# First cross-attention of a six-layer perceiver block: scores and value products by whole batches instead of half batches

## The chip, the cores and the metric

The kernel runs on one core of one Trainium2 chip. The metric is the device time of one execution in microseconds (us), the median of several runs. The three runs of the kernel before took 3551.56, 3556.49 and 3561.77 us, so the median is 3556.49 us.

## What is computed

Six residual layers follow each other: a cross-attention, a self-attention and a mixture of experts, then the same three kinds again. The change touches the first layer alone. There `x` has 128 batches of 32 rows and 128 columns, and every batch has its own context of 257 rows:

```python
qkv = (x @ qkv_w.T).reshape(B, N, 3, H, D).transpose(2, 0, 3, 1, 4)   # H=16 heads, D=8
q, kx, vx = (qkv[0], qkv[1], qkv[2])
q = rmsnorm(q, q_norm_w)
kx = rmsnorm(kx, k_norm_w)
kv = (context @ kv_y_w.T).reshape(B, M, 2, H, D).transpose(2, 0, 3, 1, 4)
ky, vy = (kv[0], kv[1])
ky = rmsnorm(ky, k_norm_w)
k = jnp.concatenate([kx, ky], axis=2)      # 257 + 32 = 289 keys
v = jnp.concatenate([vx, vy], axis=2)
attn = jax.nn.softmax(jnp.einsum('bhnd,bhmd->bhnm', q, k) * scale, axis=-1)
out = jnp.einsum('bhnm,bhmd->bhnd', attn, v).transpose(0, 2, 1, 3).reshape(B, N, C)
return out @ proj_w.T + proj_b             # added to x; its input is layernorm(x)
```

## The kernel before

`cross_attention_one` (lines 785 to 1448) works in 32 tiles; a tile is 128 rows of `x`, that is 4 batches. The 16 heads form 4 groups of 4 heads, and a group fills 32 partitions. A **unit** is half a batch, two of its four groups, so a tile has 8 units. Each engine has its own program, written out by hand: a `start`, a function `tile(t, s)` that lists the engine's steps for one tile, called twice in a loop body, and a `finish`. An engine runs its list strictly in order; between engines, semaphores say what is ready.

For every unit TensorE (PE) multiplies keys with widened queries (`scores`, L888: one product for each of two groups, 32 rows each, 289 columns) into two of the four banks of `ps_s`. VectorE (DVE) takes the maxima (`maximum`, L1275), ScalarE (ACT) the exponentials (`exp`, L1114), PE transposes the first 256 columns of each (`turn`, L902), DVE copies them out of PSUM (`keep_pT`, L1282), and PE multiplies them with the values (`mix`, L916). The units alternate between the two halves of `ps_s`.

The keys of a batch are made beside this, one batch or so ahead: `keys` (PE, L939, into `ps_x`), their squares (ACT, L1120), the sums of squares over each head (`key_sums`, PE, L946, into `ps_y`), logarithm and root (ACT, L1124 and L1127), the normalized keys (`norm_k`, DVE, L1289, into `kT`). The values of the batch (`values`, PE, L951) use `ps_y` after the sums and are copied out by ACT (L1134). Once a tile there are more steps: LayerNorm of the next tile's rows (ACT L112 and L114, DVE L1303), its transpose (`turn_x`, L957), own queries and keys (`own_qk`, L961), sums of their squares (`own_sums`, L966), own values (`own_values`, PE L969, DVE L1325 and L1328); and for the tile before: `turn_own` (L924), `mix_own` (L932), the mask of each head's own part (`keep_own_head`, DVE L1356), the shares 1/sum spread over the columns (DVE L1335 to L1348), their `gather` (L978), `combine` (DVE L1370 to L1376), `project` (L984) and the bias (L1382). What sets the order around the change is these hand-written lists: before, PE's list goes unit by unit,

```python
scores(t, s, 3)
values(t, s, 2)
mix(t, s, 1)
turn(t, s, 2)
```

so that some other product stands between any two steps of the same unit.

Of the kernel before, what the change touches and what calls it, by code (L numbers as in the profile page):

```python
# [784 lines left out]
def cross_attention_one(nc, sh, d):  # L785

# [22 lines left out]
    def col(k):  # L809
        return cols[:, COLS.index(k):COLS.index(k) + 1]  # L810

    S = signals(nc, "x", f"k_made:{BT} k_squared:{BT} kss:{BT} k_log:{BT} k_root:{BT} k:{BT} v_made:{BT} v:{BT} "
                f"kx_in:{BT} scored:{UN} maxed:{UN} exped:{UN} kept:{UN} turned:{UN} pT:{UN} mixed:{UN} "
                "stats mean log rstd normed xT_turned xT qk_made qk_squared qk_kept qkss qk_log qk_root qn kn "
                "q_wide own_made vx vl px_turned pxT mixed_all inv maskinv last_scaled spread masked summed "
                "o_made o_parts oT projected with_bias done")
    ctx_in = [Signal(nc.alloc_semaphore(name=f"x_ctx_in{s}"), 16) for s in range(2)]
    with ExitStack() as ctx:
# [5 lines left out]
        v = sb("v", 2, MC, D)  # L824
        stats, mean, rstd, logv = sb("stats", 6), sb("mean", 2), sb("rstd", 1), sb("logv", 1)
        xn, xT = sb("xn", D), sb("xT", D)
        qk, qk2, qklog, qkroot, qn, kn = sb("qk", 2 * P), sb("qk2", 2 * P), sb("qklog", 2 * P), sb("qkroot", 2 * P), sb("qn", P), sb("kn", 2, P)
# [7 lines left out]
        om, own, summed = sb("om", 2, BT, G, HG, HD), sb("own", BT, HG, N), sb("summed", BT, N)  # L835
        oT, y = sb("oT", 3, BT, N), sb("y", D)
        ps_s = ctx.enter_context(nc.psum_tensor("x_ps_s", [P, 4, WIDE], FP32))
# [6 lines left out]
        def run(eng, tile, start, finish):  # L844

            start()
            tile(0, 0, prev=False)
            tile(1, 1)
# [3 lines left out]
            tile(TILES - 2, 0)  # L852
            tile(TILES - 1, 1, nxt=False)
            finish()

# [20 lines left out]
        def _(pe):  # L876
            def scores(t, s, u):
                b, p = divmod(u, 2)
                pe.wait_ge(S["k"].sem, S["k"].upto(t, b + 1))
                pe.wait_ge(S["kx_in"].sem, S["kx_in"].upto(t, b + 1))  # L880
                if S["exped"].given(t, u - 1):
                    pe.wait_ge(S["exped"].sem, S["exped"].upto(t, u - 1))
                if u == 0:
# [22 lines left out]
            def mix(t, s, u):  # L906
                b, p = divmod(u, 2)
                pe.wait_ge(S["pT"].sem, S["pT"].upto(t, u + 1))
                pe.wait_ge(S["v"].sem, S["v"].upto(t, b + 1))
                if u == 0:  # L910
                    if S["masked"].given(t - 1):
                        pe.wait_ge(S["masked"].sem, S["masked"].upto(t - 1))
                for c in range(MC):
                    for g in range(2):
                        at = (2 * p + g) * GW
                        mm = pe.matmul(ps_o[at:at + GW, b, :], v[:, b % 2, c, at:at + GW], pT[:, u % 2, g, c, :],  # L916
# [19 lines left out]
            def keys(t, s, j):  # L936
                if j == 0:
                    ctx_wait(pe, t, s)
                pe.matmul(ps_x[:, 0:M], w("c_k"), ctxT[:, s, j, :], start=True, stop=True)\  # L939
                    .then_inc(S["k_made"].sem, 1)  # L940

            def key_sums(t, s, j):
                pe.wait_ge(S["k_squared"].sem, S["k_squared"].upto(t, j + 1))
                if S["v"].given(t, j):
                    pe.wait_ge(S["v"].sem, S["v"].upto(t, j))
                pe.matmul(ps_y[:, 0:M], same8, kraw2[:, j % 2, :], start=True, stop=True).then_inc(S["kss"].sem, 1)  # L946

# [16 lines left out]
            def own_sums(t):  # L964
                pe.wait_ge(S["qk_squared"].sem, S["qk_squared"].upto(t))
                pe.matmul(ps_y[:, 0:2 * P], same8, qk2[:, :], start=True, stop=True).then_inc(S["qkss"].sem, 1)  # L966

            def own_values(t, s):
                pe.matmul(ps_x[:, 0:D], xT[:, :], w("x_v"), start=True, stop=True)  # L969
# [3 lines left out]
            def gather(t):  # L973

                pe.wait_ge(S["spread"].sem, S["spread"].upto(t))
                for k in range(2):
                    for b in range(BT):
                        mm = pe.matmul(ps_x[:, (k * BT + b) * N:(k * BT + b + 1) * N], om[:, k, b, :, :, :], pick,  # L978
                                       start=True, stop=True)
                mm.then_inc(S["o_made"].sem, 1)  # L980

            def project(t):
                pe.wait_ge(S["oT"].sem, S["oT"].upto(t))
                pe.matmul(ps_y[:, 3 * P:4 * P], oT[:, 2, :, :], w("x_o"), start=True, stop=True)\  # L984
                    .then_inc(S["projected"].sem, 1)

            def start():
                pe.wait_ge(S["normed"].sem, S["normed"].upto(0))
# [3 lines left out]
                pe.wait_ge(S["kn"].sem, S["kn"].upto(0))  # L992
                keys(0, 0, 0)
                pe.wait_ge(S["qk_log"].sem, S["qk_log"].upto(0))
                key_sums(0, 0, 0)
                values(0, 0, 0)
                pe.wait_ge(S["k"].sem, S["k"].upto(0, 1))
                own_values(0, 0)

            def tile(t, s, prev=True, nxt=True):  # L1000
                n = 1 - s
                scores(t, s, 0)
                if prev:
                    mix(t - 1, n, UN - 2)
                pe.wait_ge(S["vl"].sem, S["vl"].upto(t))
                pe.wait_ge(S["vx"].sem, S["vx"].upto(t))
                keys(t, s, 1)
                if prev:
                    turn(t - 1, n, UN - 1)

                scores(t, s, 1)
                if prev:
                    if S["with_bias"].given(t - 2):
                        pe.wait_ge(S["with_bias"].sem, S["with_bias"].upto(t - 2))
                key_sums(t, s, 1)
                if prev:
                    mix(t - 1, n, UN - 1)
                    turn_own(t - 1, n)
                values(t, s, 1)
                pe.wait_ge(S["k"].sem, S["k"].upto(t, 2))  # L1020
                if nxt:
                    turn_x(t + 1)

                scores(t, s, 2)
                if nxt:
                    pe.wait_ge(S["xT"].sem, S["xT"].upto(t + 1))
                keys(t, s, 2)
                turn(t, s, 0)
                if prev:
                    mix_own(t - 1, n)  # L1030
                key_sums(t, s, 2)
                turn(t, s, 1)
                mix(t, s, 0)

                scores(t, s, 3)
                values(t, s, 2)
                mix(t, s, 1)
                turn(t, s, 2)
                pe.wait_ge(S["k"].sem, S["k"].upto(t, 3))
                if nxt:  # L1040
                    own_qk(t + 1)

                scores(t, s, 4)
                if nxt:
                    pe.wait_ge(S["qk_kept"].sem, S["qk_kept"].upto(t + 1))
                keys(t, s, 3)
                pe.wait_ge(S["v"].sem, S["v"].upto(t, 3))
                if nxt:
                    own_sums(t + 1)
                mix(t, s, 2)  # L1050
                turn(t, s, 3)
                if nxt:
                    pe.wait_ge(S["qk_log"].sem, S["qk_log"].upto(t + 1))
                key_sums(t, s, 3)

                scores(t, s, 5)
                mix(t, s, 3)
                values(t, s, 3)
                turn(t, s, 4)
                pe.wait_ge(S["k"].sem, S["k"].upto(t, 4))  # L1060
                if prev:
                    gather(t - 1)

                scores(t, s, 6)
                if prev:
                    pe.wait_ge(S["oT"].sem, S["oT"].upto(t - 1))
                if nxt:
                    keys(t + 1, n, 0)
                mix(t, s, 4)
                turn(t, s, 5)  # L1070
                pe.wait_ge(S["v"].sem, S["v"].upto(t, 4))
                if nxt:
                    key_sums(t + 1, n, 0)

                scores(t, s, 7)
                mix(t, s, 5)
                if nxt:
                    values(t + 1, n, 0)
                turn(t, s, 6)
                if nxt:  # L1080
                    pe.wait_ge(S["k"].sem, S["k"].upto(t + 1, 1))
                    own_values(t + 1, n)
# [1861 lines left out]
```

## Time and profile before

| | |
|---|---|
| median of 3 runs | 3556.49 us (3551.56 to 3561.77) |
| profiled execution: span | 3551.5 us, 5.0 us under the median and 0.06 us under the fastest run, which is taken as its own time |
| first cross-attention | from the start to about 907 us |
| PE busy | 2862.8 us, 81% of the span |
| DVE busy | 2216.1 us, 62% |
| ACT busy | 1615.1 us, 45% |
| POOL (GpSimd) busy | 1392.7 us, 39% |

The page gives busy shares over all six layers, which have different limits. For a change in one layer its own stretch is read: the table of windows gives span, busy time of each engine and the granted clock of TensorE for a stretch, and the timeline shows the start and duration of each step. The end of a row is its start plus its duration; engines begin a step before the record of the last one ends where nothing has to be waited for, so the time a step occupies is the distance between two starts. A matmul in fp32 leaves two records, hence counts such as x4 for two products.

### The profile page before, as it was taken

How to read it: one execution, taken by the hardware profiler on the slowest of the kernel's cores; microseconds unless marked ns; L12 is line 12 of the kernel's file. 1: busy time of each engine (PE TensorE's matmuls, PEld its weight loads, DVE VectorE, ACT ScalarE, POOL GpSimd, SP SyncE). 2: the span in 40 equal slices, each digit the busy share in tenths (PEclk: the TensorE clock that was granted, in tenths of full speed). 3: DMA queues.
4: the chain of work that ended last, by engine and by line, in shares of the span. 5: the costliest groups of instructions: out<-in, count | busy, mean ns of one | idle time of the engine just before them, and what ended most of it. 6: DMA issues, size and time to landing. Idle time of an engine off the chain costs nothing. (4 is left out here: it accounts for less than half of the span.)

```text
span 3551.5 us, 84986 instructions
## 1 busy us (share of the span) xinstructions
PE 2862.8 (81%) x28352; PEld 2271.5 (64%) x28352; DVE 2216.1 (62%) x6112; ACT 1615.1 (45%) x4701; POOL 1392.7 (39%) x2320
## 2 busy tenths in 40 slices
PE   7999999999666614995999999999996776664990
PEld 4666666666555504995778777777785665553670
DVE  4766776776577742664776677766765555665342
ACT  4666666666444401332444444444444555563440
POOL 1222222222177751004777777777752220212006
PEclk9999999999877756997999999999997997886995
DMA  2000000000011144663111111111100000002212
GB/s 85 19 23 18 18 18 20 21 18 13 5 48 48 50 169 118 175 173 88 36 34 31 32 35 34 34 29 34 34 17 1 1 0 5 16 15 90 69 52 72
DMA packets 158458, 159.70 MB, mean 45 GB/s; under 512 B 23457, under 2 KB 137377, under 8 KB 157473
## 3 DMA queue, kind: packets, MB, share of 16 engines
q1 hardware_dynamic: 83872, 89.23, 8.3%
q0 software_dynamic: 20480, 41.98, 4.0%
q10 hardware_dynamic: 53888, 25.70, 2.5%
q8 instruction: 123, 2.02, 0.2%
q14 instruction: 95, 0.77, 0.1%
HBM read 103.35 MB, written 53.48 MB: 44 GB/s over the span
## 5 line engine op out<-in xcount | busy, mean ns | idle before, releaser
L1780 ACT ACTIVATE y_prob<-y_ps_s,y_mx 128x514 f32<-128x514 f32 x256 | 176.3, 689 | 450.5 <-DVE y_mx L1988 450.5
L1913 POOL DMA_INDIRECT y_picked<-f_ys,idy x256 | 246.3, 962 | 328.3 <-POOLq L98 286.0
L2288 POOL DMA_INDIRECT f_xs<-acc,f_idx x256 | 260.2, 1017 | 151.7 <-issue 77.7
L83 POOL TENSOR_TENSOR x_px<-x_prob,consts 128x64 f32<-128x64 f32 x256 | 75.6, 295 | 560.4 <-ACT x_prob L1114 560.4
L1594 PEld LDWEIGHTS y_ps_o<-y_v,y_pT 128*128 128x128 f32 x2048 | 248.8, 191 | 59.5 <-issue 42.0
L1594 PE MATMUL y_ps_o<-y_v,y_pT 128*128 128x64 f32 x2048 | 272.1, 276 | 10.9 <-DVE y_om L2081 9.6
L1114 ACT ACTIVATE x_prob<-x_ps_s,x_mx 128x289 f32<-128x289 f32 x512 | 250.4, 495 | 45.9 <-DVE x_mx L1275 42.3
L1282 DVE COPY x_pT<-x_ps_t 128x512 f32<-128x512 f32 x256 | 176.9, 691 | 146.3 <-PE x_ps_t L902 142.2
L1988 DVE TENSOR_REDUCE y_mx<-y_ps_s 128x1 f32<-128x514 f32 x256 | 175.8, 687 | 64.4 <-PE y_ps_s L1566 62.5
L1788 ACT ACTIVATE y_pT<-y_ps_t 128x512 f32<-128x512 f32 x256 | 152.7, 596 | 139.1 <-PE y_ps_t L1580 138.9
L888 PE MATMUL x_ps_s<-x_kT,x_wide 32*128 32x289 f32 x1024 | 195.3, 458 | 3.2 <-issue 3.2
L1275 DVE TENSOR_REDUCE x_mx<-x_ps_s 128x2 f32<-128x578 f32 x256 | 192.8, 753 | 7.7 <-PE x_ps_s L888 3.4
L1863 POOL TENSOR_TENSOR y_ka<-y_ka,y_ka_sin 128x257 f32<-128x257 f32 x128 | 139.3, 1088 | 129.6 <-DVE y_ka_sin L1998 129.6
L916 PE MATMUL x_ps_o<-x_pT,x_v 128*32 128x128 f32 x2048 | 163.2, 281 | 1.7 <-DVE x_pT L1282 1.3
L2288 POOL DMA_INDIRECT g_xs<-g_rows,g_idx x64 | 61.9, 968 | 260.3 <-DVE g_idx L661 245.2
L902 PE MATMUL x_ps_t<-consts,x_prob 128*128 128x128 f32 x1024 | 161.5, 281 | 0.1
L1580 PE MATMUL y_ps_t<-consts,y_prob 128*128 128x128 f32 x1024 | 158.2, 277 | 0.2
L916 PEld LDWEIGHTS x_ps_o<-x_pT,x_v 128*32 128x32 f32 x2048 | 93.6, 110 | 81.3 <-issue 51.0
L2006 DVE TENSOR_TENSOR y_v<-y_ps_x,rows 128x512 f32<-128x512 f32 x128 | 88.1, 688 | 85.1 <-PE y_ps_x L106 85.1
L902 PEld LDWEIGHTS x_ps_t<-consts,x_prob 128*128 128x128 f32 x1024 | 119.8, 143 | 30.7 <-issue 21.1
L2446 PE MATMUL fe_ps_x<-consts,fe_xg 128*128 128x128 f32 x320 | 62.3, 276 | 92.2 <-DMA fe_xg<-f_xs 92.2
L2742 POOL DMA_INDIRECT g_picked<-g_ys,g_idy x64 | 60.5, 945 | 185.0 <-PEq L2734 165.8
(489 smaller groups left out, 8420.5 us busy)
## 6 DMA issues: line engine op xcount, KB each, us to landing
fe_xg<-f_xs SPq DMA_DIRECT2D x320, 64.0 KB, 2.1
f_ys<-fe_yk ACTq DMA_DIRECT2D x160, 128.0 KB, 2.3
x_ctxT<-ctx_dram SPq DMA_DIRECT2D x32, 514.0 KB, 3.5
y_ctxT<-ctx_dram SPq DMA_DIRECT2D x32, 514.0 KB, 3.5
f_weights<-w_one_dram SPq DMA_DIRECT2D x1, 10240.0 KB, 29.3
ge_xg<-g_xs SPq DMA_DIRECT2D x72, 64.0 KB, 1.8
g_ys<-ge_yk ACTq DMA_DIRECT2D x72, 64.0 KB, 1.5
f_xs<-acc,f_idx POOLq DMA_INDIRECT x256
```

The lines of the kernel that those rows point to most:

```text
L888: mm = pe.matmul(ps_s[:, gg, 0:KEYS], wide[mine, s, b, :, :], kT[mine, b % 2, :], start=True, stop=True)
L902: mm = pe.transpose(ps_t[:, (g * MC + c) * P:(g * MC + c + 1) * P], prob[:, p, g, c * P:(c + 1) * P], ident)
L916: mm = pe.matmul(ps_o[at:at + GW, b, :], v[:, b % 2, c, at:at + GW], pT[:, u % 2, g, c, :], start=(b == 0 and c == 0), stop=False, skip_gr ...
L1114: ins = act.activation(prob[:, p, g, :], ps_s[:, gg, 0:KEYS], ACT.Exp, bias=mx[:, p, g:g + 1], accum_out=den[:, s, b, gg:gg + 1])
L1275: dve.tensor_reduce(mx[:, p, :], ps_s[:, 2 * p:2 * p + 2, 0:KEYS], AX.X, ALU.max, negate=True)\
L1282: dve.tensor_copy(pT[:, u % 2, :, :, :], ps_t[:, :].rearrange("p (g c n) -> p g c n", g=2, c=MC))\
L1580: mm = pe.transpose(ps_t[:, (g * MC + c) * P:(g * MC + c + 1) * P], prob[:, p, g, c * P:(c + 1) * P], ident)
L1594: mm = pe.matmul(ps_o[:, b, at:at + GW], pT[:, u % 2, g, c, :], v[:, b % 2, c, g * D + at:g * D + at + GW], start=(u == 0 and g == 0 and c ...
L1780: ins = act.activation(prob[:, p, :, :], ps_s[:, 2 * p:2 * p + 2, 0:M], ACT.Exp, bias=mx[:, p:p + 1], accum_out=den[:, s, b, p:p + 1])
L1913: pool.indirect_dma_start(out=picked[:, t % 2, k * D:(k + 1) * D], out_offset=None, in_=ys, in_offset=bass.IndirectOffsetOnAxis(ap=idy[:, ...
L1988: dve.tensor_reduce(mx[:, p:p + 1], ps_s[:, 2 * p:2 * p + 2, 0:M], AX.XY, ALU.max, negate=True)\
L2288: pool.indirect_dma_start(out=self.xs, out_offset=bass.IndirectOffsetOnAxis(ap=self.idx[:, t, k:k + 1], axis=0), in_=self.normed[:, t, :], ...
```

## The change

The change rewrites the lists of all five engines for this layer.

- `scores` now makes all four groups of a batch at once (four products on four row groups into all four banks) and waits until both units of the last batch are exponentiated. `mix` now makes all four groups of a batch at once too (eight products on four column groups).
- PE's list goes batch by batch: scores, sums of squared keys of the next batch (`key_sums`), transpose of the batch before's second unit, values of the next batch, one of the once-a-tile steps, `mix` of the batch before, keys of the batch after next, transpose of this batch's first unit.
- DVE takes over the copy of the values (from ACT) and of `pxT` (from ACT). It gives the shares' multiplications and spreads, the own keys' and queries' normalization, the sum over heads and the last addition of `combine` to POOL; ACT gives the square of own queries and keys to POOL.
- `project` of a tile moves from the end of the next tile to the first batch of the tile after that, the gather goes to `ps_y`, the own sums to `ps_x`.

The core of the diff:

```diff
-            def scores(t, s, u):
-                b, p = divmod(u, 2)
+            def scores(t, s, b):
                 pe.wait_ge(S["k"].sem, S["k"].upto(t, b + 1))
...
-                if S["exped"].given(t, u - 1):
-                    pe.wait_ge(S["exped"].sem, S["exped"].upto(t, u - 1))
+                if S["exped"].given(t, 2 * b):
+                    pe.wait_ge(S["exped"].sem, S["exped"].upto(t, 2 * b))
...
-                for g in range(2):
-                    gg = 2 * p + g
-                    mine = slice(gg * GW, (gg + 1) * GW)
-                    mm = pe.matmul(ps_s[:, gg, 0:KEYS], wide[mine, s, b, :, :], kT[mine, b % 2, :],
+                for g in range(G):
+                    mine = slice(g * GW, (g + 1) * GW)
+                    mm = pe.matmul(ps_s[:, g, 0:KEYS], wide[mine, s, b, :, :], kT[mine, b % 2, :],
                                    start=True, stop=True)
...
+                for b in range(BT):
+                    one, two = ahead(t, s, b, 1, nxt), ahead(t, s, b, 2, nxt)
+                    spare_x = (("xT", t + 1), ("qk_kept", t + 1), ("qk_log", t + 1), ("vl", t + 1))[b] if nxt else None
...
+                    scores(t, s, b)
+                    if one:
+                        key_sums(*one, spare=spare_y)
+                    if b:
+                        turn(t, s, 2 * b - 1)
...
+                    if one:
+                        values(*one)
...
+                    if b:
+                        mix(t, s, b - 1)
+                    elif prev:
+                        turn_own(t - 1, n)
+                    if two:
+                        keys(*two, spare=spare_x)
+                    if b == 0 and before:
+                        y_free(one[0], one[2])
+                        project(t - 2)
+                    if b == 0 and prev:
+                        mix(t - 1, n, BT - 1)
+                        mix_own(t - 1, n)
+                    if b == 2 and prev:
+                        y_free(one[0], one[2])
+                        gather(t - 1)
+                    turn(t, s, 2 * b)
...
+                for b in range(BT):
+                    one = ahead(t, s, b, 1, nxt)
...
+                    if b == 0 and nxt:
+                        norm_x(t + 1)
+                    maximum(t, s, 2 * b)
+                    if one:
+                        norm_k(*one)
+                    if b:
+                        keep_pT(t, s, 2 * b - 1)
...
+                    maximum(t, s, 2 * b + 1)
+                    if one:
+                        keep_values(*one)
...
+                    if b == 1 and nxt:
+                        keep_qk(t + 1)
+                    if b == 1 and prev:
+                        keep_own_head(t - 1)
...
+                    keep_pT(t, s, 2 * b)
```

How this moves instructions is seen best at three places. In the rows, `x2` or `x3` counts equal instructions, and the brackets name the semaphores that are waited for. First PE around the second batch of a tile (batch 1), before from the fourth unit's scores to the fifth's:

```order
L888 MATMUL x_ps_s<-x_kT,x_wide 128x289 [waits x_exped,x_kx_in,x_k]
L888 MATMUL x_ps_s<-x_kT,x_wide 128x289
L951 MATMUL x_ps_y<-W,x_ctxT 128x128 [waits x_k_log]
L951 MATMUL x_ps_y<-W,x_ctxT 128x128
L916 MATMUL x_ps_o<-x_pT,x_v 32x128 [waits x_v,x_pT]
L916 MATMUL x_ps_o<-x_pT,x_v 32x128 x3
L902 MATMUL x_ps_t<-consts,x_prob 128x128 [waits x_pT,x_exped]
L902 MATMUL x_ps_t<-consts,x_prob 128x128 x3
L961 MATMUL x_ps_x<-x_xT,W 128x128 [waits x_xT,x_k]
L962 MATMUL x_ps_x<-x_xT,W 128x128
L888 MATMUL x_ps_s<-x_kT,x_wide 128x289 [waits x_exped,x_kx_in,x_k]
```

The same place now, from the transpose behind the sums to the next scores:

```order
L900 MATMUL x_ps_t<-consts,x_prob 128x128 x3
L956 MATMUL x_ps_y<-W,x_ctxT 128x128 [waits x_k_log]
L956 MATMUL x_ps_y<-W,x_ctxT 128x128
L973 MATMUL x_ps_x<-x_xT,W 128x128 [waits x_xT,x_k]
L974 MATMUL x_ps_x<-x_xT,W 128x128
L913 MATMUL x_ps_o<-x_pT,x_v 32x128 [waits x_masked,x_v,x_pT]
L913 MATMUL x_ps_o<-x_pT,x_v 32x128 x7
L941 MATMUL x_ps_x<-x_ctxT,W 128x257 [waits x_k,x_qk_kept]
L900 MATMUL x_ps_t<-consts,x_prob 128x128 [waits x_pT,x_exped]
L900 MATMUL x_ps_t<-consts,x_prob 128x128 x3
L886 MATMUL x_ps_s<-x_kT,x_wide 128x289 [waits x_exped,x_kx_in,x_k]
```

Two short `mix` and `turn` steps of different units between the scores have become one `mix` of eight products, and that first `mix` of the tile, which waits for `x_masked`, now stands ahead of keys, transpose and the next scores. On DVE the same batch before (third and fourth unit):

```order
L1275 TENSOR_REDUCE x_mx<-x_ps_s 128x2 [waits x_exped,x_scored]
L1282 COPY x_pT<-x_ps_t 128x512 [waits x_mixed,x_turned]
L1356 TENSOR_TENSOR x_own<-x_ps_o,consts 128x512 [waits x_mixed_all]
L1282 COPY x_pT<-x_ps_t 128x512 [waits x_mixed,x_turned]
L1289 SCALAR_TENSOR_TENSOR x_kT<-x_ps_x,cols,x_kroot 128x257 [waits x_scored,x_k_root]
L1362 TENSOR_REDUCE x_summed<-x_own 128x128 [waits x_masked]
L1275 TENSOR_REDUCE x_mx<-x_ps_s 128x2 [waits x_exped,x_scored]
```

and now:

```order
L1296 TENSOR_REDUCE x_mx<-x_ps_s 128x2 [waits x_exped,x_scored]
L1316 SCALAR_TENSOR_TENSOR x_kT<-x_ps_x,cols,x_kroot 128x257 [waits x_scored,x_k_root]
L1303 COPY x_pT<-x_ps_t 128x512 [waits x_mixed,x_turned]
L1296 TENSOR_REDUCE x_mx<-x_ps_s 128x2 [waits x_exped,x_scored]
L1323 COPY x_v<-x_ps_y 128x256 [waits x_mixed,x_v_made]
L1344 COPY x_qk<-x_ps_x 128x256 [waits x_qkn,x_qk_made]
L1367 TENSOR_TENSOR x_own<-x_ps_o,consts 128x512 [waits x_summed,x_mixed_all]
```

The mask of the own heads (`x_own`, which signals `x_masked`) has moved from the third place of the batch to the seventh, behind the keys' normalization and the second maxima. Third, PE at the gather, before:

```order
L978 MATMUL x_ps_x<-consts,x_om 128x32 [waits x_spread,x_k]
L978 MATMUL x_ps_x<-consts,x_om 128x32 x7
L888 MATMUL x_ps_s<-x_kT,x_wide 128x289 [waits x_exped,x_kx_in,x_k]
L888 MATMUL x_ps_s<-x_kT,x_wide 128x289
L939 MATMUL x_ps_x<-x_ctxT,W 128x257 [waits x_ctx_in0,x_oT]
```

and now, in batch 2:

```order
L941 MATMUL x_ps_x<-x_ctxT,W 128x257 [waits x_k,x_qk_log,x_ctx_in0]
L990 MATMUL x_ps_y<-consts,x_om 128x32 [waits x_spread,x_v]
L990 MATMUL x_ps_y<-consts,x_om 128x32 x3
L993 MATMUL x_ps_y<-consts,x_om 128x32 [waits x_spread_last]
L993 MATMUL x_ps_y<-consts,x_om 128x32 x3
L900 MATMUL x_ps_t<-consts,x_prob 128x128 [waits x_pT,x_exped]
```

The gather now stands behind keys that wait for the logarithm of the own sums (`x_qk_log`).

## Rows read from the trace of the kernel before

**Rows 1.** Windows: stretch, its us, busy (count) by engine, PEclk, DMA share, GB/s

```profile
53.45:846.37 792.92, 772.43 (x6528) 523.14 (x6526) 556.07 (x1160) 486.83 (x1598) 178.24 (x637) 0.99 0.07 19
...
271.79:300.69 28.90, 28.03 (x227) 18.80 (x226) 19.50 (x42) 17.17 (x57) 6.16 (x22) 0.94 0.06 18
300.69:327.67 26.98, 26.39 (x226) 17.93 (x226) 18.84 (x40) 16.40 (x56) 6.16 (x22) 1.00 0.06 20
327.67:354.95 27.28, 26.47 (x228) 17.94 (x227) 19.46 (x42) 17.12 (x57) 6.16 (x22) 1.00 0.07 19
...
2747.88:2928.79 180.91, 142.12 (x3229) 119.98 (x3222) 99.84 (x304) 104.31 (x301) 44.32 (x59) 0.93 0.00 1
```

**Rows 2.** Timeline of PE in one tile: start us, us, instruction, count

```profile
302.47 0.60 PE L902 MATMUL x_ps_t<-consts,x_prob 128*128 128x128 f32 x4
303.00 0.76 PE L888 MATMUL x_ps_s<-x_kT,x_wide 32*128 32x289 f32 x4
303.69 0.70 PE L946 MATMUL x_ps_y<-x_k,consts 128*128 128x257 f32 x2
...
308.36 1.08 PE L932 MATMUL x_ps_o<-x_pxT,x_vx 128*32 128x128 f32 x32
309.37 0.70 PE L946 MATMUL x_ps_y<-x_k,consts 128*128 128x257 f32 x2
309.91 0.60 PE L902 MATMUL x_ps_t<-consts,x_prob 128*128 128x128 f32 x4
310.44 0.63 PE L916 MATMUL x_ps_o<-x_pT,x_v 128*32 128x128 f32 x8
311.00 0.76 PE L888 MATMUL x_ps_s<-x_kT,x_wide 32*128 32x289 f32 x4
...
315.19 0.67 PE L966 MATMUL x_ps_y<-x_qk,consts 128*128 128x256 f32 x2
...
319.61 1.87 PE L978 MATMUL x_ps_x<-consts,x_om 128*128 128x32 f32 x16
321.41 0.76 PE L888 MATMUL x_ps_s<-x_kT,x_wide 32*128 32x289 f32 x4
```

**Rows 3.** Timeline of ACT in the same tile

```profile
301.80 0.29 ACT L112 ACTIVATE x_logv<-x_mean,eps 128x1 f32<-128x1 f32 x1 [1.01 <-DVE x_mean L1297]
302.12 0.20 ACT L114 ACTIVATE x_rstd<-x_logv 128x1 f32<-128x1 f32 x1
...
304.43 0.48 ACT L1124 ACTIVATE x_klog<-x_ps_y,eps 128x257 f32<-128x257 f32 x1 [0.39 <-PE x_ps_y L946]
304.93 0.42 ACT L1127 ACTIVATE x_kroot<-x_klog 128x257 f32<-128x257 f32 x1
...
315.90 0.47 ACT L112 ACTIVATE x_qklog<-x_ps_y,eps 128x256 f32<-128x256 f32 x1
```

**Rows 4.** Timeline of DVE in the same tile

```profile
301.00 0.15 DVE L1328 COPY x_vlT<-x_ps_x 128x4 f32<-128x4 f32 x1
...
302.45 0.34 DVE L1303 TENSOR_SCALAR x_xn<-x,x_mean,x_rstd 128x128 f32 x1
303.19 0.69 DVE L1282 COPY x_pT<-x_ps_t 128x512 f32<-128x512 f32 x1 [0.41 <-PE x_ps_t L902]
303.80 0.76 DVE L1275 TENSOR_REDUCE x_mx<-x_ps_s 128x2 f32<-128x578 f32 x1
305.39 0.48 DVE L1289 SCALAR_TENSOR_TENSOR x_kT<-x_ps_x,cols,x_kroot 128x257 f32<-128x257 f32 x1 [0.82 <-ACT x_kroot L1127]
305.79 0.24 DVE L1333 RECIPROCAL x_inv<-x_den 128x16 f32<-128x16 f32 x1
...
314.19 0.41 DVE L1310 COPY x_qk<-x_ps_x 128x256 f32<-128x256 f32 x1
```

**Rows 5.** PE groups of the second self-attention: busy us, mean ns, idle before

```profile
L308 PE MATMUL b_ps<-consts,b_prob 128*128 128x128 f32 x120 | 18.2, 292 | 28.3 <-ACT b_prob L441 28.3
```

**Rows 6.** POOL groups of the first cross-attention, same columns

```profile
L1231 POOL TENSOR_TENSOR x_wide<-x_qn,consts 128x512 f32<-128x512 f32 x24 | 24.8, 1035 | 0.0
```

More of the change, by code:

```diff
@@ L846, in run @@
             start()
-            tile(0, 0, prev=False)
-            tile(1, 1)
+            tile(0, 0, prev=False, before=False)
+            tile(1, 1, before=False)
             with eng.Fori(1, TILES // 2 - 1) as i:
@@ L851, in run, with ahead @@
                 tile(i * 2 + 1, 1)
-            tile(TILES - 2, 0)
-            tile(TILES - 1, 1, nxt=False)
+            tile(TILES - 2, 0, more=False)
+            tile(TILES - 1, 1, nxt=False, more=False)
             finish()
+        def ahead(t, s, b, n, nxt):
+            if b + n < BT:
+                return t, s, b + n
+            return (t + 1, 1 - s, b + n - BT) if nxt else None
         @block.sync
@@ L975, in gather @@
                 pe.wait_ge(S["spread"].sem, S["spread"].upto(t))
[L976 to L979, printed above, removed]
+                for b in range(BT):
+                    pe.matmul(ps_y[:, b * N:(b + 1) * N], om[:, 0, b, :, :, :], pick, start=True, stop=True)
+                pe.wait_ge(S["spread_last"].sem, S["spread_last"].upto(t))
+                for b in range(BT):
+                    mm = pe.matmul(ps_y[:, P + b * N:P + (b + 1) * N], om[:, 1, b, :, :, :], pick, start=True, stop=True)
                 mm.then_inc(S["o_made"].sem, 1)
@@ L1001, in tile @@
+            def tile(t, s, prev=True, before=True, nxt=True, more=True):
                 n = 1 - s
[L1002 to L1076, printed above, removed]
@@ L1087, in finish @@
             def finish():
                 t, s = TILES - 1, 1
-                mix(t, s, UN - 2)
                 turn(t, s, UN - 1)
-                mix(t, s, UN - 1)
+                project(t - 1)
                 turn_own(t, s)
+                mix(t, s, BT - 1)
                 mix_own(t, s)
@@ L1202, in finish, with tile @@
-            def finish():
-                t = TILES - 1
-                keep_own(t)
-            run(act, tile, start, finish)
+                square(0, 0, 1)
+            def tile(t, s, prev=True, before=True, nxt=True, more=True):
+                for b in range(BT):
+                    one, two = ahead(t, s, b, 1, nxt), ahead(t, s, b, 2, nxt)
+                    if one:
+                        log(*one)
+                    if b == 0 and nxt:
+                        norm_x(t + 1)
+                    if one:
+                        root(*one)
+                    exp(t, s, 2 * b)
+                    if b == 0 and nxt:
+                        keep_xT(t + 1)
+                    if b == 2 and nxt:
+                        own_logs(t + 1)
+                    exp(t, s, 2 * b + 1)
+                    if two:
+                        square(*two)
+                    if b == 2 and nxt:
+                        own_root(t + 1)
@@ L1208, in _, with own_keys @@
+            run(act, tile, start, lambda: None)
         @block.gpsimd
         def _(pool):
-            def own_keys(t, s, j):
-                pool.wait_ge(S["kn"].sem, S["kn"].upto(t))
-                if S["scored"].given(t, 2 * j - 2):
-                    pool.wait_ge(S["scored"].sem, S["scored"].upto(t, 2 * j - 2))
-                copy(pool, kT[:, j % 2, M:KEYS], kn[:, s, j * N:(j + 1) * N], sh["one"]).then_inc(S["kx_in"].sem, 1)
+            def own_keys(t, s, b):
+                pool.wait_ge(S["qkn"].sem, S["qkn"].upto(t))
+                if S["scored"].given(t, b - 1):
+                    pool.wait_ge(S["scored"].sem, S["scored"].upto(t, b - 1))
+                copy(pool, kT[:, b % 2, M:KEYS], qkn[:, 1, b * N:(b + 1) * N], col("x_kn")).then_inc(S["kx_in"].sem, 1)
@@ new lines, in spread, with sum_heads @@
+            def spread(t, k, src, after, before, done):
+                pool.wait_ge(S[after].sem, S[after].upto(t))
+                if S[before].given(t - 1):
+                    pool.wait_ge(S[before].sem, S[before].upto(t - 1))
+                copy(pool, om[:, k, :, :, :, :].rearrange("p b g h d -> p (b g h) d"),
+                     bc(src[:, :, :, :].rearrange("p b g h -> p (b g h)").unsqueeze(2), (P, BT * H, HD)), sh["one"])\
+                    .then_inc(S[done].sem, 1)
+            def sum_heads(t):
+                pool.wait_ge(S["masked"].sem, S["masked"].upto(t))
+                if S["o_parts"].given(t - 1):
+                    pool.wait_ge(S["o_parts"].sem, S["o_parts"].upto(t - 1))
+                pool.tensor_tensor(half[:, :, :, :], own[:, :, 0:2, :], own[:, :, 2:4, :], ALU.add)\
+                    .then_inc(S["halved"].sem, 1)
+                pool.wait_ge(S["halved"].sem, S["halved"].upto(t))
+                pool.tensor_tensor(summed[:, :, :], half[:, :, 0, :], half[:, :, 1, :], ALU.add)\
+                    .then_inc(S["summed"].sem, 1)
@@ new lines, in tile @@
+                for b in range(BT):
+                    one = ahead(t, s, b, 1, nxt)
+                    if b == 0 and prev:
+                        invert(t - 1, n)
+                    if b == 0 and nxt:
+                        norm_x(t + 1)
+                    maximum(t, s, 2 * b)
+                    if one:
+                        norm_k(*one)
+                    if b:
+                        keep_pT(t, s, 2 * b - 1)
+                    elif prev:
+                        keep_pT(t - 1, n, UN - 1)
+                    maximum(t, s, 2 * b + 1)
+                    if one:
+                        keep_values(*one)
+                    if b == 0 and prev:
+                        keep_own(t - 1)
+                    if b == 0 and before:
+                        with_bias(t - 2)
+                    if b == 1 and nxt:
+                        keep_qk(t + 1)
+                    if b == 1 and prev:
+                        keep_own_head(t - 1)
+                    if b == 2 and prev:
+                        combine(t - 1, n)
+                    if b == 3 and nxt:
+                        own_values(t + 1, n)
+                    keep_pT(t, s, 2 * b)
+                    if b == 3 and more:
+                        moments(t + 2)
```

443 lines of the change are left out of this document (207 added, 236 removed).

## The prediction

> **What bounds the kernel now.** I read the windows first. Over 29 tiles of the first cross-attention (792.92 us, 27.34 us each) PE is busy for 772.43 us, 97%, and DVE, the next, for 70% [rows 1]. A tile takes 26.98 or 27.28 us in turn, the second with the loop's jump in it, at a granted clock of 1.00 (2.4 GHz); the one tile shown with 0.94 takes 28.90 [rows 1]. So PE sets the pace here, not a wait. The timeline says why: the steps of PE stand shoulder to shoulder, each start being the end of the last step's occupation [rows 2]. The other engines' rows then give what a result costs that somebody waits for [rows 3, 4].
>
> **What the change takes from PE.** Two groups' scores occupy 0.69 us (303.00 to 303.69) and four records of them take no longer than the time of two after each other, so the row groups run beside each other [rows 2]. I take 0.69 for four groups too; then a tile saves 4 x 0.69 = 2.8 us. A `mix` of two column groups occupies 0.56 (310.44 to 311.00); `mix_own`, 32 records on four column groups, 1.01 (308.36 to 309.37), so 16 records on four groups cost about 0.56 and a tile saves 4 x 0.56 = 2.2 us [rows 2]. PE's own work falls from 26.39 [rows 1] to about 21.4 us per tile. Bounds for the scores: 0.69 if all four run together, 1.38 if they run in two turns. The Trainium skill (TensorE: Matmul & The Clock Gate, Part 3, measured speedup) gives 3.07 times for four row groups, measured at 512 columns; by that the block would be an estimated 4/3.07 x 0.69 = 0.90 us and a tile 0.8 us longer than in my sum; no row here shows four row groups at once.
>
> **What it adds: a chain that is now in line.** Scores of a batch fill all four banks and wait for both units of the last batch, so nothing of two batches overlaps on `ps_s`; and PE's list puts each step behind the one before. I follow a batch from the start of its scores. Sums of squares start at 0.69, ACT's logarithm 0.74 later (303.69 to 304.43) at 1.43, the root 0.50 later, it takes 0.42, and DVE normalizes the keys 0.04 after that, at 2.39 [rows 2 to 4]. That step occupies 0.40 (305.39 to 305.79), the eviction of a transpose behind it 0.61 (303.19 to 303.80), the second maxima, at 0.76 less the same 0.08 of overlap, 0.68 [rows 4]; DVE is at 4.08. The copy of the values, priced like the 0.41 of the 256-column copy less 0.08, takes it to 4.41 [rows 4].
> Batch 1: the copy of own queries and keys, the same again, 4.74; the mask of the own heads, 512 columns like an eviction, 0.69, done 5.43. The tile's first `mix` waits for it, and keys, transpose and scores stand behind: handoff 0.07, `mix` 0.56, keys 0.54 (as 309.37 to 309.91), transpose 0.53 (302.47 to 303.00): **7.1 us** [rows 2, 4].
> Batch 2: keys are normalized at 2.87; with a double wait of 0.1 the own sums start at 3.0; their logarithm 0.71 later takes 0.47, ends 4.2; keys 0.54 from 4.3, the gather 1.80 (319.61 to 321.41), transpose 0.53: **7.1 us** [rows 2 to 4].
> Batch 3: DVE at 4.41 evicts own values, 0.61 and 0.15, to 5.2; keys from 5.3, transpose: **6.3 us** [rows 2, 4].
> Batch 0: DVE's first step is the LayerNorm of the next tile, which waits for ACT's pair behind the logarithm (1.43, the logarithm's 0.48 less 0.08, the pair's 0.52 from 301.80 to 302.32: 2.35); then 0.34 less 0.08 for itself, maxima 0.68, keys 0.40, eviction done at 4.4; PE then runs `turn_own` 0.53, keys 0.54, the projection (at most the 0.54 of a sums product; I take 0.4), `mix` 0.56, `mix_own` 1.01, transpose 0.53: **8.1 us** [rows 2 to 4].
> The sum is 28.6 us, plus half the jump of 0.30 per pair of tiles [rows 1], 28.75. PE then waits some 7 us of each tile. Against 27.34 that is +1.4 us.
>
> **What is moved at no cost.** POOL gets the spreads, own norms, head sums and the join. Its busy time was 6.16 us of 26.98 [rows 1]; a 512-column product takes 1.04 [rows 6], so the two spreads, and as much again for all the rest, add about 5 us, to 11. What waits for it (next tile's queries, sums before `combine`) has a batch's time in hand; were POOL late, the queries would delay scores by what it is late, at most one such product, 1.04 a tile. ACT loses 2.5 us and waits more. No queue of transfers is passed: the context load keeps its place. The first and last tiles lose and gain parts; I set these ends to 0, within 4 us.
>
> **The clock.** The granted clock was 0.94 over one tile and cost 28.90 - 26.98 = 1.92 us there, for 0.06 x 28.90 = 1.73 us of lost clock; PE had run the gather's narrow products and a short wait before [rows 1, 2]. The second self-attention, where PE is busy for 142.12 of 180.91 us, was granted 0.93 (12.7 us lost) and has 15 waits, 28.3 us in all, 1.9 each, for ACT's probabilities [rows 1, 5]: 0.84 us lost per wait, worth 0.93. The new tile has one wait of that size (batch 1, from the own products at 3.5 to 5.5) and two of 1.2 to 1.3 (batches 0 and 3). Bounds: 0 if none counts, 2.8 us a tile if all three do; I take one and a half, 1.4, because one equals the rows' wait and the others are two thirds of it.
>
> **The sum.** 29 tiles x (28.75 + 1.4 - 27.34) = 29 x 2.8 = +81 us. The profiled execution has 3551.5 us, so 3632.5; the median of the runs lies 5 us above it: **3637 us**.
>
> **Rivals.**
> *Faster: PE's own work is the tile.* If what PE waits for were ready early, a tile would go down towards 21.4 us; the mechanism is that PE stays the bound with less to do, the place PE's queue behind each scores block. It decides where waits and lost clock together are under 27.34 - 21.4 = 5.9 us a tile; I count 8.7. At half of mine, 25.75, it gives 29 x -1.6 = -46, 3510 us; with none, 29 x -5.9, 3385. For it speaks PE's 97% with every other engine at 70% or less [rows 1]; against it the sum of the chain, whose members each have a row. Chance 0.12.
> *No change.* The clock stays at 1.00 and the chain is a good 1 us a tile shorter than counted (0.3 a batch): 27.4, about 3558 us. It needs both. Chance 0.08.
> *Four row groups run in two turns.* Each scores block takes 1.38: 4 x 0.69 x 29 = +80 on top, 3717 us. For it: rows show only two together [rows 2]. Against: the four column groups of `mix_own` do run together [rows 2]. Chance 0.06.
> That the change doesn't do what it says is out: the order of PE shows four products per scores and eight per `mix`.
> The forecast, slower with the clock anywhere between its bounds (3597 to 3677 us), has 0.74.
>
> **Range and chances.** A difference of about 0.3%, 10.7 us, can be told from none. Slower by more: 0.74 + 0.06 = 0.80; within it 0.08; faster 0.12. The range has to leave out no more than 0.2: below, most of the faster and equal cases, above, the two turns of the row groups; 3560 to 3690, where the lower end lets the chain be 1.3 us a tile shorter without any cost of the clock, and the upper half a microsecond longer with all of it.
>
> **What would show it.** Right: a tile of 29 to 31 us; PE's busy share there down to 75 to 80% with idle time ahead of `mix` whose releaser is the DVE row of `x_own`, and ahead of keys; sums of squares start 0.7 us behind the scores and the second maxima start 3.4 us behind them; stretches of half clock (1.2 GHz) in most tiles. Wrong: PE near 95% busy in a tile of 25 us or less; scores blocks of 1.3 us or more; a clock at 1.00 throughout would take 41 us off the forecast. If POOL rows release PE or DVE, what I set to nothing was not.

## The result, and the profile after

The changed kernel takes **3663.43 us** (median of 4 runs, 3662.34 to 3666.23) against 3555.26 us of the kernel before beside it (4 runs, 3551.56 to 3561.77): the ratio is 1.0304, with a 95% interval of [1.0289, 1.0318]. It is slower by 108 us. The forecast was 3637 us, range 3560 to 3690, with 0.80 for slower.

First the windows of the changed kernel: 29 tiles from one `turn_x` to another, two single tiles, then at full clock a batch 0 of a tile with the loop's jump, a batch 3 and a batch 0 of a tile without it [columns as in rows 1].

```profile
58.15:948.43 890.28, 709.96 (x6524) 496.86 (x6524) 519.45 (x1073) 418.31 (x1423) 324.73 (x898) 0.93 0.06 17
...
303.67:334.19 30.52, 24.20 (x226) 16.78 (x226) 17.97 (x38) 14.35 (x50) 11.21 (x31) 0.94 0.06 17
334.19:365.79 31.60, 25.44 (x226) 18.16 (x226) 17.95 (x38) 14.56 (x50) 11.21 (x31) 0.89 0.06 17
...
392.15:400.27 8.12, 6.24 (x81) 4.46 (x80) 5.30 (x13) 3.83 (x15) 3.10 (x9) 1.00 0.00 0
...
416.30:422.73 6.43, 4.85 (x45) 3.33 (x44) 4.31 (x9) 3.26 (x11) 2.48 (x7) 1.00 0.00 0
422.73:430.60 7.87, 6.23 (x80) 4.43 (x79) 5.18 (x13) 3.82 (x15) 3.10 (x9) 1.00 0.00 0
```

The mean tile takes 890.28 / 29 = 30.70 us where it took 27.34 [rows 1]. PE is busy for 709.96 of 890.28 us, 80%, where it was 97%; its work did fall, its waits grew by more. The mean granted clock fell from 0.99 to 0.93. Nothing else is near a bound: DVE 58%, ACT 47%, POOL 36%.

Next the timeline of PE from the end of one batch 3 into batch 1 of the next tile; the bracket is the idle time ahead of a row and what ended it [answers to rows 2].

```profile
421.67 0.70 PE L941 MATMUL x_ps_x<-x_ctxT,W 128*128 128x257 f32 x2 [1.02 <-DVE x_vlT L1353]
...
426.63 0.32 PE L969 MATMUL x_ps_x<-consts,x_xn 128*128 128x128 f32 x1 [1.22 <-DVE x_kT L1316]
...
430.60 0.77 PE L886 MATMUL x_ps_s<-x_kT,x_wide 32*128 32x289 f32 x8
431.30 0.70 PE L951 MATMUL x_ps_y<-x_k,consts 128*128 128x257 f32 x2
431.84 0.60 PE L900 MATMUL x_ps_t<-consts,x_prob 128*128 128x128 f32 x4
432.57 0.71 PE L956 MATMUL x_ps_y<-W,x_ctxT 128*128 128x128 f32 x4
433.54 0.49 PE L973 MATMUL x_ps_x<-x_xT,W 128*128 128x128 f32 x2 [0.26 <-DVE x_kT L1316]
433.87 0.39 PE L974 MATMUL x_ps_x<-x_xT,W 128*128 128x128 f32 x2
436.16 0.65 PE L913 MATMUL x_ps_o<-x_pT,x_v 128*32 128x128 f32 x16 [1.90 <-DVE x_own L1367]
436.73 0.92 PE L941 MATMUL x_ps_x<-x_ctxT,W 128*128 128x257 f32 x2
437.44 1.06 PE L900 MATMUL x_ps_t<-consts,x_prob 128*128 128x128 f32 x4
```

The scores of four row groups (8 records, 430.60) occupy PE for 0.70 us until the sums start, as long as two groups did, 0.69 [rows 2]. The `mix` of 16 records occupies 0.57. The waits that the forecast named stand in the brackets: 1.90 for the mask, 1.22 for the keys' normalization ahead of `turn_x`, 1.02 for the own values. The transpose at 437.44 is stretched, 1.06 where 0.60 is usual: it runs at half clock (1.2 GHz), which the clock records have from 437.09 to 440.50, behind the wait of 1.90.

The chain that makes the mask late, on ACT and then on DVE, in the same batch [answers to rows 3, 4]:

```profile
432.04 0.48 ACT L1097 ACTIVATE x_klog<-x_ps_y,eps 128x257 f32<-128x257 f32 x1 [2.89 <-PE x_ps_y L951]
432.55 0.42 ACT L1102 ACTIVATE x_kroot<-x_klog 128x257 f32<-128x257 f32 x1
```

```profile
431.44 0.76 DVE L1296 TENSOR_REDUCE x_mx<-x_ps_s 128x2 f32<-128x578 f32 x1
433.00 0.49 DVE L1316 SCALAR_TENSOR_TENSOR x_kT<-x_ps_x,cols,x_kroot 128x257 f32<-128x257 f32 x1 [0.80 <-ACT x_kroot L1102]
433.40 0.68 DVE L1303 COPY x_pT<-x_ps_t 128x512 f32<-128x512 f32 x1
434.00 0.75 DVE L1296 TENSOR_REDUCE x_mx<-x_ps_s 128x2 f32<-128x578 f32 x1
434.67 0.42 DVE L1323 COPY x_v<-x_ps_y 128x256 f32<-128x256 f32 x1
435.00 0.42 DVE L1344 COPY x_qk<-x_ps_x 128x256 f32<-128x256 f32 x1
435.33 0.68 DVE L1367 TENSOR_TENSOR x_own<-x_ps_o,consts 128x512 f32<-128x512 f32 x1
```

Counted from the scores at 430.60, the keys' normalization starts at 2.40 and the second maxima at 3.40; the forecast had 2.39 and 3.4. DVE idles 0.80 us ahead of the keys' normalization, with the second maxima queued behind it, whose scores were done by 431.4 (430.60 + 0.77).

The summed waits of PE over the 29 tiles (us in total, times, longest) show how regular this is:

```profile
PE x_ps_o L913 <- DVE x_own L1367: 55.2, 29, 1.9
PE x_ps_x L969 <- DVE x_kT L1316: 39.8, 30, 1.5
PE x_ps_x L941 <- DVE x_vlT L1353: 29.6, 29, 1.0
```

No row of POOL releases PE or DVE in that list of waits: its 11.2 us of a tile cost no time (each of its spreads takes 1.04 us, as the product of [rows 6] did). The probabilities' wait in the second self-attention [rows 5] is as before, 28.4 us in 15 waits.

In the trace's clock records TensorE falls to half clock 36 times in the 29 tiles, 122.9 us in all; before, 4 times in the 792.9 us, 13.7 us. 29 of the 36 begin in batch 1, about 10 us after `turn_x`, which is behind the wait for the mask; the other 7 begin within 0.8 us after `turn_x`.

### The profile page after: what moved, and what is told of

It reads as the page before. It is cut to its first block and busy times, and to the rows that moved or that the text cites. A ratio compares the mean times of both kernels' runs of the same rounds, so it can differ in the third digit from the quotient of the medians.

```text
span 3660.5 us, 85305 instructions
## 1 busy us (share of the span) xinstructions
PE 2797.1 (76%) x28352; PEld 2244.7 (61%) x28352; DVE 2177.5 (59%) x6017; ACT 1541.2 (42%) x4509; POOL 1555.2 (42%) x2608
## 5 line engine op out<-in xcount | busy, mean ns | idle before, releaser
L1097 ACT ACTIVATE x_klog<-x_ps_y,eps 128x257 f32<-128x257 f32 x128 | 61.0, 477 | 305.3 <-PE x_ps_y L951 305.3
L900 PE MATMUL x_ps_t<-consts,x_prob 128*128 128x128 f32 x1024 | 172.2, 295 | 0.9 <-DVE x_pT L1303 0.9
L900 PEld LDWEIGHTS x_ps_t<-consts,x_prob 128*128 128x128 f32 x1024 | 138.5, 155 | 34.3 <-issue 14.9
L913 PE MATMUL x_ps_o<-x_pT,x_v 128*32 128x128 f32 x2048 | 91.9, 301 | 61.3 <-DVE x_own L1367 59.7
L941 PE MATMUL x_ps_x<-x_ctxT,W 128*128 128x257 f32 x256 | 105.1, 499 | 38.4 <-DVE x_vlT L1353 31.6
```

The source lines that it names most:

```text
L900: mm = pe.transpose(ps_t[:, (g * MC + c) * P:(g * MC + c + 1) * P], prob[:, p, g, c * P:(c + 1) * P], ident)
```

## The experiments

Three questions were open. Is the chain through DVE and ACT what makes the tile, term by term? What does the clock's part hang on? And can the chain be shortened far enough that PE's smaller work pays? Each edit is against the changed kernel. "Tile" is the mean of the 29 tiles between `turn_x` steps, "at full clock" a tile without a half-clock stretch.

| kernel | median us | ratio to before | tile | at full clock | half-clock stretches, us |
|---|---|---|---|---|---|
| changed | 3663.43 | 1.0304 [1.0289, 1.0318] | 30.70 | none (batches add up to 28.7 and 29.0) | 36, 122.9 |
| mask early | 3602.11 | 1.0126 [1.0108, 1.0145] | 29.14 | 27.5 to 27.7 | 31, 105.8 |
| wait filled | 3656.02 | 1.0276 [1.0257, 1.0296] | 30.69 | none | 36, 122.9 |
| sums first | 3586.47 | 1.0084 [1.0064, 1.0104] | 28.30 | 27.7, 27.8 | 17, 58.0 |
| maxima paired | 3634.20 | 1.0212 [1.0195, 1.0229] | 29.73 | 28.0, 28.15 | 27, 116.0 |
| mask early, maxima paired | 3597.81 | 1.0107 [1.0090, 1.0124] | 28.74 | 26.8, 26.9 | 27, 133.1 |
| the same, LayerNorm later | 3517.77 | **0.9892 [0.9874, 0.9911]** | 26.20 | 25.7, 26.1 | 6, 20.5 |

The kernel before beside them took 3556.76 us (7 runs; maxima paired and mask early with maxima paired: 3560.13). The last three columns are read from one profiled execution of each kernel. For the mask early it is 10 us above the median, for maxima paired 12 us below it, elsewhere within 4 us.

**The mask early.** DVE:

```diff
+                    if b == 0 and prev:
+                        keep_own_head(t - 1)
                     if b == 1 and nxt:
                         keep_qk(t + 1)
-                    if b == 1 and prev:
-                        keep_own_head(t - 1)
```

> The mask of the own heads (DVE) moves from the seventh place of batch 1 to the end of batch 0, ahead of the last eviction there, where the trace of the changed kernel shows DVE idle for 1.74 us. Theory A (the steps in line set the tile, and the long wait ahead of the mix makes the clock fall): batch 1 goes from 7.1 to about 6.0 us at full clock, because keys then wait for the copy of own queries instead; the falls to half clock that followed this wait become fewer, so that between none and 1.4 us per tile are left: a tile of 27.6 to 29.0 us instead of 30.7, 3566 to 3610 us in all. Rival B (the clock falls as often whatever this wait does): a tile of 29.5, 3626 us. Rival C (another wait of the same length takes its place): 3663 us, no change.

Measured: 3602.11 us, a saving of 61 us, inside theory A's range. Batch 1 shrinks to 5.93 us at full clock and a tile to 27.5 to 27.7. The mask in the chain was the cause of that wait. But the clock fell 31 times all the same, now around `turn_x` (16) and in batch 3 (15). So what theory A says of the clock is not shown: in the profiled execution some 1.6 us a tile are left for it (29.14 less 27.56, the mean at full clock), and A had at most 1.4.

**The wait for the mask filled with work.** PE, in batch 1 behind the own queries and keys, three products that nobody reads:

```diff
                             own_qk(t + 1)
+                            pe.wait_ge(S["pT"].sem, S["pT"].upto(t, 2))
+                            for _ in range(3):
+                                pe.matmul(ps_t[:, 0:2 * P], w("c_k"), ctxT[:, s, b, 0:2 * P], start=True, stop=True)
```

> The order of the changed kernel is kept; PE makes three products that nobody reads, 256 columns each, into ps_t in the wait ahead of the mix of batch 1 (about 1.4 us of the 1.9 us that PE waits for the mask). Nothing else on the path changes. If that wait makes the clock fall (theory A), four of the five falls in four tiles go: a tile of about 29.1 instead of 30.7 us, about 3615 us in all, with more work on PE than before. If the falls come from elsewhere (rival B), the time stays at 3663 us or rises by up to 10 us, and the rows of granted clock keep five falls in four tiles.

Measured: 3656.02 us. Theory A missed, and the sign of rival B came: five falls in four tiles. The wait was filled, as PE's timeline of this kernel shows:

```profile
185.39 0.77 PE L886 MATMUL x_ps_s<-x_kT,x_wide 32*128 32x289 f32 x8
...
188.93 1.56 PE L1039 MATMUL x_ps_t<-x_ctxT,W 128*128 128x256 f32 x6
190.95 0.65 PE L913 MATMUL x_ps_o<-x_pT,x_v 128*32 128x128 f32 x16 [0.45 <-DVE x_own L1370]
...
192.59 0.77 PE L886 MATMUL x_ps_s<-x_kT,x_wide 32*128 32x289 f32 x8
...
199.78 0.77 PE L886 MATMUL x_ps_s<-x_kT,x_wide 32*128 32x289 f32 x8
```

1.90 us of idle time became 0.45, and no fall begins there any more. Yet there are again 36: 21 begin 0.5 to 1.4 us after `turn_x`, which waits 1.1 to 1.5 us for the keys' normalization, and 15 in batch 3, whose keys wait 1.0 us for the own values. The tile is 30.69. So the clock's cost does not belong to the one longest wait: with that gone, the next ones take it over. The rows also give batches 1 and 2 at full clock, 7.20 and 7.19 us (starts of L886), and 7.27 for batch 1 of a tile with the loop's jump; the products stand where PE would wait, and the mask still comes last. In the changed kernel neither batch is ever free of half clock.

**The sums ahead of the scores.** The change put the sums directly behind the scores; here they stand ahead of them in batches 0 to 2:

```diff
+                    if one and b < 3:
+                        key_sums(*one, spare=spare_y)
                     scores(t, s, b)
-                    if one:
+                    if one and b == 3:
                         key_sums(*one, spare=spare_y)
```

> In batches 0, 1 and 2 the sums of squared keys stand ahead of the scores again instead of behind them. Theory A (the path of a batch runs through the sums, logarithm, root and DVE's normalization, not through the scores): scores come about 0.67 us later, the logarithm 0.56 us earlier; DVE's first maxima then hold the normalization, so 0.24 us is won in batches 1 and 2 and 0.56 us in batch 0, about 1.0 us per tile: 3632 us. Rival D (the scores lead the path, so that the change's place for the sums is what serves): each of three batches gets 0.67 us longer, 2.0 us per tile, 3725 us.

Measured: 3586.47 us. The tile at full clock came out at 27.7 to 27.8, that is 1.1 under the 28.85 of the changed kernel (the mean of 28.69 and 29.01), for an expected 1.0. The gain in time is larger than expected, since the clock fell only 17 times. The longest wait is the 1.90 for the mask, as in the changed kernel with its 36 falls, so the length of the longest wait does not set their number.

**The maxima paired.** The second maxima go directly behind the first, into DVE's idle 0.80:

```diff
                     maximum(t, s, 2 * b)
+                    maximum(t, s, 2 * b + 1)
                     if one:
                         norm_k(*one)
...
-                    maximum(t, s, 2 * b + 1)
```

> Edit: in the first cross-attention DVE takes a batch's second maxima directly behind the first, ahead of the keys' normalization and of the transpose's eviction; nothing else is changed. Theory A (the chain through DVE is the tile): the keys' root is ready only 2.39 us behind the scores, so in batches 1 and 3 the 0.68 us of the second maxima slip into DVE's own wait and the mask and the own values come 0.68 us earlier each, -1.36 us a tile; in batch 0, where the LayerNorm fills that wait, the keys come 0.68 later and the batch grows by about 0.3. Clean tile 28.75 - 1.1 = 27.65; with the falls of the clock as in the changed kernel 29.6 a tile, 31 x -1.1 = -34 us, about 3629 us. The wait for the mask shortens from 1.90 to about 1.2. Rival E (only the mask's own place counts, DVE has time elsewhere): batch 3 keeps its wait of 1.0 for the own values and only batch 1 gains, less batch 0's loss: -0.4 a tile, about 3651 us.

Measured: 3634.20 us. PE's waits in its timeline:

```profile
395.78 0.64 PE L913 MATMUL x_ps_o<-x_pT,x_v 128*32 128x128 f32 x16 [1.23 <-DVE x_own L1367]
...
409.30 0.70 PE L941 MATMUL x_ps_x<-x_ctxT,W 128*128 128x257 f32 x2 [0.35 <-DVE x_vlT L1353]
...
414.94 0.33 PE L969 MATMUL x_ps_x<-consts,x_xn 128*128 128x128 f32 x1 [1.89 <-DVE x_kT L1316]
```

A batch 0 of this kernel at full clock, in a tile without the loop's jump:

```profile
410.37:418.80 8.43, 6.12 (x80) 4.51 (x80) 5.25 (x13) 3.93 (x15) 3.10 (x9) 1.00 0.00 0
```

The wait for the mask goes from 1.90 to 1.23 and that for the own values from 1.02 to 0.35: 0.67 each, for an expected 0.68. Rival E falls. What was mis-sized is batch 0, where the keys come later by all of the second maxima: the wait ahead of `turn_x` goes from 1.22 to 1.89, and the batch grows from 7.87 to 8.43, by 0.56 and not 0.3. So the tile at full clock is 28.0 to 28.15 instead of 27.65. The time comes within 5 us of the expected 3629 although the chain gained less, since the clock cost less too: 116.0 us of half clock for 122.9, in an execution that lies 12 us under the median.

**Both.** The two edits together.

> Edit: the mask of the own heads in batch 0 and the second maxima directly behind the first; it is the version that beat the kernel before, without its third part (the LayerNorm behind the maxima in batch 0). Theory A: clean tile 27.6 (mask early alone) less 0.68 in batch 3, about 26.95, and the LayerNorm's place is worth the rest, 26.95 - 25.9 = 1.05 us a tile; with some falls of the clock about 3559 us, between 3545 and 3580. Rival F (the LayerNorm's place alone makes the difference between 27.6 and 25.9, the maxima nothing): clean tile 27.6, about 3602 us. Rival G (it is the two orders of the maxima and not the LayerNorm): clean tile 25.9, about 3520 us.

Measured: 3597.81 us. This gave the clearest separation of chain and clock. The tile at full clock is 26.8 to 26.9 (two of the 29 tiles), as theory A has it, and not the 27.6 of F or the 25.9 of G. The time is that of F, for a reason that F does not name, and outside the 3545 to 3580 of A, which had too little for the clock. Its windows, all 29 tiles and batches 1 to 3 of one:

```profile
57.84:891.30 833.46, 710.46 (x6524) 508.54 (x6524) 522.40 (x1073) 413.71 (x1421) 323.58 (x898) 0.92 0.06 18
...
404.39:409.65 5.26, 4.87 (x45) 3.32 (x44) 4.00 (x8) 3.15 (x11) 1.86 (x6) 1.00 0.00 0
409.65:416.84 7.19, 6.62 (x59) 4.89 (x58) 3.89 (x8) 4.04 (x14) 3.76 (x11) 1.00 0.24 73
416.84:422.61 5.77, 4.86 (x46) 3.33 (x45) 4.30 (x9) 3.16 (x11) 2.46 (x7) 1.00 0.00 0
```

The clock over the tiles is 0.92, lower than the 0.93 of the changed kernel: the falls are 27, about one a tile, but 12 of them last 6.8 us, and 15 the 3.4 of the changed kernel, 133.1 / 27 = 4.9 in the mean. All begin in batch 0, around the wait ahead of `turn_x`, which is now 1.8 to 2.1 us long. In batches 1 to 3 PE is idle for 0.4, 0.6 and 0.9 us. What is left sits in batch 0, on DVE of this kernel:

```profile
396.71 0.35 DVE L1337 TENSOR_SCALAR x_xn<-x,x_mean,x_rstd 128x128 f32 x1 [0.91 <-ACT x_rstd L114]
396.98 1.42 DVE L1296 TENSOR_REDUCE x_mx<-x_ps_s 128x2 f32<-128x578 f32 x2
398.31 0.47 DVE L1316 SCALAR_TENSOR_TENSOR x_kT<-x_ps_x,cols,x_kroot 128x257 f32<-128x257 f32 x1
```

DVE waits 0.91 us, from 395.80, for the LayerNorm's root, with both maxima queued behind it, though PE had their scores done by 395.1 (they start at 394.35 and take 0.77); the keys, and PE's `turn_x` with them, follow.

**The LayerNorm behind the maxima as well.** The third edit on top of the two:

```diff
+                    maximum(t, s, 2 * b)
+                    maximum(t, s, 2 * b + 1)
                     if b == 0 and nxt:
                         norm_x(t + 1)
-                    maximum(t, s, 2 * b)
-                    maximum(t, s, 2 * b + 1)
```

> Three moves on DVE alone: the mask as in the first run, the second maxima of a batch directly behind the first (DVE idles there for 0.8 us waiting for the root), and in batch 0 the LayerNorm of the next tile behind both maxima. Theory A: at full clock batch 0 goes from 7.9 to 7.6, batch 1 from 7.2 to 5.3, batch 2 stays at 7.1 (own logarithm, keys, gather), batch 3 from 6.3 to 5.65: 25.9 us with the loop's jump, and with some 0.4 us for the clock 26.3, so 3663 - 31 x 4.4 = 3527 us, under the kernel before (3555). Rival E (the clock and not the order makes the tile long, and the waits only move): a tile of 28 to 29 us, 3580 to 3610 us.

Measured: 3517.77 us, ratio 0.9892 [0.9874, 0.9911]. It beats both kernels: 39 us or 1.1% under the one before. Its windows, the 29 tiles, one tile, and batches 1 to 3 of one; then the same place on DVE:

```profile
54.91:814.79 759.88, 661.18 (x6524) 473.01 (x6524) 517.22 (x1073) 412.09 (x1423) 323.52 (x898) 0.99 0.06 20
344.26:369.95 25.69, 22.48 (x225) 16.05 (x226) 17.78 (x38) 14.09 (x49) 11.12 (x31) 1.00 0.06 20
...
399.92:405.27 5.35, 4.88 (x46) 3.33 (x45) 4.01 (x8) 3.15 (x11) 1.86 (x6) 1.00 0.00 0
405.27:412.45 7.18, 6.62 (x59) 4.88 (x58) 3.89 (x8) 4.04 (x14) 3.75 (x11) 1.00 0.23 73
412.45:418.22 5.77, 4.86 (x46) 3.33 (x45) 4.31 (x9) 3.16 (x11) 2.45 (x7) 1.00 0.00 0
```

```profile
393.85 1.43 DVE L1296 TENSOR_REDUCE x_mx<-x_ps_s 128x2 f32<-128x578 f32 x2
395.19 0.34 DVE L1337 TENSOR_SCALAR x_xn<-x,x_mean,x_rstd 128x128 f32 x1
395.45 0.48 DVE L1316 SCALAR_TENSOR_TENSOR x_kT<-x_ps_x,cols,x_kroot 128x257 f32<-128x257 f32 x1
```

The maxima fill the time in which ACT makes the root. Batches 1 to 3 take 5.35, 7.18 and 5.77 us for the 5.3, 7.1 and 5.65 of theory A, and rival E, with its tile of 28 to 29, falls. The tile at full clock loses another 0.95 us (26.85 to 25.9), and the clock is back at 0.99. Of the 83.5 us between the profiled spans of the last two kernels, 29 x 0.95 = 28 come from the chain, and 29 x (1.9 - 0.3) = 46 from the clock (1.9 is 28.74 - 26.85, 0.3 is 26.20 - 25.9); the other 10 lie outside the 29 tiles.

## Why the prediction was right

**PE's own work.** The four row groups run beside each other: 0.70 us, against 0.69 taken and bounds of 0.69 to 1.38. The rival of two turns is out. The Trainium skill (TensorE: Matmul & The Clock Gate, Part 3, measured speedup) has 3.07 times for four row groups, by which the block would be an estimated 0.90 us, if one group alone took the 0.69 of two; the row shows 0.70, and the measurement decides. The `mix` occupies 0.57 (0.56 taken). PE's busy time in a tile at full clock is 22.48 us in the last experiment, where 21.4 was taken; 1.1 us of the saving do not show in it. This moves nothing here, since the chain sets the tile; how much of it is the ends of records ahead of waits, which count as busy, was not separated.

**The chain.** At full clock batch 0 takes 7.87 us (8.1 forecast), batches 1 and 2 7.20 and 7.19 (7.1 each; measured with the wait filled), batch 3 6.43 (6.3): 28.69. In a tile with the loop's jump batch 0 takes 8.12 and batch 1 7.27: 29.01. The mean is 28.85, against 28.75. That it is so close is in part luck: batch 0 was forecast some 0.25 too long (its terms add up to 7.97, or 8.04 with a handoff, and not to 8.1, and the jump came on top), the other three together 0.35 too short. The experiments move its members one by one, by about what the rows priced: 0.67 for the second maxima in two places, 1.1 for the sums, 7.20 to 5.93 for the mask; only in batch 0 do the second maxima cost 0.56 where 0.3 was expected. Of the 3.36 us by which a tile grew, the chain makes 28.85 - 27.34 = 1.51. What the steps that the change gave to DVE add to it by themselves was not tried; all runs keep them there. The rival of no change had both a shorter chain, 27.4, and a clock of 1.00, and got neither.

**The clock was mis-sized.** The forecast took one and a half waits of 0.93, 1.4 us a tile; measured is 30.70 - 28.85 = 1.85, within its bounds of 0 to 2.8. The clock records agree in size: half of 122.9 us is 2.1 us of lost clock a tile. The step that failed is the pricing wait by wait. Filling the wait that counted fully left the tile at 30.69, so a sum over waits has no fixed members.

**The ends were mis-sized.** "29 tiles" times the difference left out tiles that the change lengthens as well. Behind the last `turn_x` stand nearly two more tiles and the finish of the layer; up to the second layer's first step they take 65.5 us instead of 56.05: +9.5, where the forecast put 0 within 4. The later layers add 2.7. The sum as measured is 29 x (30.70 - 27.34) = 97.4, + 9.5 + 2.7 - 0.6 at the start: 109 us, the difference of the two spans. The forecast had 81 of it: of the 28 us missing, 29 x (0.45 + 0.10) = 16 are the clock's and the chain's, and 12 the ends'.

**POOL at no cost** held, with 11.2 us a tile for the 11 expected. (In the last experiment, with three steps of DVE moved, POOL's `x_pl` does end 14 waits of PE, 4.1 us in all over the 29 tiles.)

**The rival on the other side** (PE's own work is the tile) was right in its condition. It asked that waits and lost clock together come under 5.9 us a tile, or 4.9 with PE's work at the 22.48 measured. With three edits of DVE's order they come to 26.20 - 22.48 = 3.7, and the kernel is faster. Nothing in the change forbade it; the order of DVE's list did.

## What to carry to other kernels

When a change makes an engine's work shorter by doing it in larger pieces, follow one piece through the other engines first: with one buffer of four banks there was no second unit to fill PE's time, and 4 us less of PE's work became 3.4 us more per tile. On an engine that runs its list strictly in order, put what is already ready ahead of what waits for another engine; here moving three DVE steps, with no instruction added or removed, was worth 146 us. Price the granted clock for a stretch as a whole, with a wide range, and not wait by wait.

## What was not expected of the hardware

The clock's falls change place without changing their number: 36 in the changed kernel and 36 with its longest wait filled, behind waits of 1.90 us in the one and of 1.0 to 1.5 in the other. They follow neither the longest wait alone (17 falls with a wait of 1.90 when the sums come first, 31 with no wait above 1.5 when the mask comes early) nor PE's idle time alone: PE idles 123.0 us in the 29 tiles with mask and maxima moved (833.46 - 710.46) and 180.3 in the changed kernel, and the clock was lower in the former, 0.92 against 0.93, in fewer but longer stretches, 27 of 4.9 us in the mean. What decides whether a wait is followed by half clock, and for how long, stays open; no run here isolates it, and whether the moment at which a wait comes counts beside its length was not tried. With no wait over 0.4 us left but one of 0.8 to 1.4 us in each tile the clock returned to 0.99.
